# The input streams of a 17-tap convolution, laid out with the graphs innermost

## The diff under test

The tiles h_hi, h_lo and h_sum hold their columns by place (node pair) and then by graph, where before they held them by graph and then by place. h1 is written in that order too: its ReLU reads PSUM in jumps of one graph. A tap's operand is then one unbroken run of columns. The products leave PSUM in the same order as they went in, and the instructions that read PSUM (conv_odd, conv_even, take_q) turn it back to graph order in their access patterns. No instruction is added or removed.

```diff
-        h_hi = sb("h_hi", [3, Q, PHW], F32R)
-        h_lo = sb("h_lo", [3, Q, PHW], F32R)
-        h_sum = sb("h_sum", [H])
+        h_hi = sb("h_hi", [3, PHW, Q], F32R)
+        h_lo = sb("h_lo", [3, PHW, Q], F32R)
+        h_sum = sb("h_sum", [PHASE, Q])
...
-        def phases_q(tile):
-            return tile.rearrange("p (q c r) -> p r q c", q=Q, r=2)
+        def by_place(ap):
+            return ap.rearrange("p (q n) -> p n q", q=Q)
+        def places(tile):
+            return tile.rearrange("p (n q) -> p n q", q=Q)
+        def place_phases(tile):
+            return tile.rearrange("p (c r q) -> p r c q", r=2, q=Q)
+        def by_graph_phase(ps):
+            return ps.rearrange("p (c q) -> p q c", q=Q)
...
-            return tile[:, :, :, PAD // 2:PAD // 2 + PHASE]
+            return tile[:, :, PAD // 2:PAD // 2 + PHASE]
...
-                    mm = split_product(ps, unit, h_hi[:, src, :, j:j + width], h_lo[:, src, :, j:j + width], j == 0, j == count - 1)
+                    mm = split_product(ps, unit, h_hi[:, src, j:j + width], h_lo[:, src, j:j + width], j == 0, j == count - 1)
...
-                act.activation(h1[:, :], ps_2[:, :], ACT.Relu, bias=aff[:, 2:3], scale=aff[:, 0:1]).then_inc(s_h1, 1)
+                act.activation(places(h1[:, :]), by_place(ps_2[:, :]), ACT.Relu, bias=aff[:, 2:3], scale=aff[:, 0:1]).then_inc(s_h1, 1)
...
-                act.copy(inside(h_hi)[:, 0:2], phases_q(h1[:, :])).then_inc(s_h1hi, 1)
+                act.copy(inside(h_hi)[:, 0:2], place_phases(h1[:, :])).then_inc(s_h1hi, 1)
...
-                act.copy(inside(h_hi)[:, 2], h_sum[:, :].rearrange("p (q c) -> p q c", q=Q)).then_inc(s_hshi, 1)
+                act.copy(inside(h_hi)[:, 2], h_sum[:, :, :]).then_inc(s_hshi, 1)
...
-                act.activation(conv_q[:, :, :].rearrange("p q c -> p (q c)"), ps_r[:, 0:Q * WIDE],
+                act.activation(conv_q[:, :, :], by_graph_phase(ps_r[:, 0:Q * WIDE]),
...
-                dve.tensor_tensor(h_sum[:, :], phases(h1[:, :])[:, 0, :], phases(h1[:, :])[:, 1, :], ALU.add).then_inc(s_hs, 1)
+                dve.tensor_tensor(h_sum[:, :, :], place_phases(h1[:, :])[:, 0], place_phases(h1[:, :])[:, 1], ALU.add).then_inc(s_hs, 1)
...
-                dve.scalar_tensor_tensor(out=conv[:, H:W], in0=ps_n[:, H:W], scalar=aff[:, 1:2], in1=x2T_b[:, H:W],
+                dve.scalar_tensor_tensor(out=by_graph(conv[:, H:W]), in0=by_graph_phase(ps_n[:, H:W]), scalar=aff[:, 1:2], in1=by_graph(x2T_b[:, H:W]),
...
-                dve.scalar_tensor_tensor(out=conv[:, 0:H], in0=ps_n[:, 0:H], scalar=aff[:, 1:2], in1=conv[:, 0:H],
+                dve.scalar_tensor_tensor(out=by_graph(conv[:, 0:H]), in0=by_graph_phase(ps_n[:, 0:H]), scalar=aff[:, 1:2], in1=by_graph(conv[:, 0:H]),
...
-                pool.tensor_tensor(inside(h_lo)[:, 0:2], phases_q(h1[:, :]), inside(h_hi)[:, 0:2].bitcast(F32), ALU.subtract).then_inc(s_h1lo, 1)
+                pool.tensor_tensor(inside(h_lo)[:, 0:2], place_phases(h1[:, :]), inside(h_hi)[:, 0:2].bitcast(F32), ALU.subtract).then_inc(s_h1lo, 1)
```

More of the change, by code:

```diff
@@ L990, in low_h1 @@
                 free(dve, s_conv2ps, g)
-                dve.tensor_tensor(inside(h_lo)[:, 0:2], phases_q(h1[:, :]), inside(h_hi)[:, 0:2].bitcast(F32), ALU.subtract).then_inc(s_h1lo, 1)
+                dve.tensor_tensor(inside(h_lo)[:, 0:2], place_phases(h1[:, :]), inside(h_hi)[:, 0:2].bitcast(F32), ALU.subtract).then_inc(s_h1lo, 1)
             def sum_h1(g):
@@ L1030, in conv_odd @@
                 free(dve, s_convlo, g)
-                dve.scalar_tensor_tensor(out=conv[:, H:W], in0=ps_n[:, H:W], scalar=aff[:, 1:2], in1=x2T_b[:, H:W],
+                dve.scalar_tensor_tensor(out=by_graph(conv[:, H:W]), in0=by_graph_phase(ps_n[:, H:W]), scalar=aff[:, 1:2], in1=by_graph(x2T_b[:, H:W]),
                                          op0=ALU.mult, op1=ALU.add).then_inc(s_zodd, 1)
-                dve.scalar_tensor_tensor(out=conv[:, 0:H], in0=ps_n[:, H:W], scalar=aff[:, 4:5], in1=x2T_b[:, 0:H],
+                dve.scalar_tensor_tensor(out=by_graph(conv[:, 0:H]), in0=by_graph_phase(ps_n[:, H:W]), scalar=aff[:, 4:5], in1=by_graph(x2T_b[:, 0:H]),
                                          op0=ALU.mult, op1=ALU.add).then_inc(s_zp, 1)
@@ L1252, in low_sum @@
                 free(pool, s_conv2ps, g)
-                pool.tensor_tensor(inside(h_lo)[:, 2], h_sum[:, :].rearrange("p (q c) -> p q c", q=Q), inside(h_hi)[:, 2].bitcast(F32),
+                pool.tensor_tensor(inside(h_lo)[:, 2], h_sum[:, :, :], inside(h_hi)[:, 2].bitcast(F32),
                                    ALU.subtract).then_inc(s_hslo, 1)
```

## The computation

```python
h = _bn(_conv1d(xc, conv1_w, 0), bn1_g, bn1_b, bn1_m, bn1_v)
h = jax.nn.relu(h)
h = _bn(_conv1d(h, conv2_w, 8), bn2_g, bn2_b, bn2_m, bn2_v)
x_conv = jnp.transpose(jax.nn.relu(h + xc), (0, 2, 1))
...
x_in = jnp.concatenate([x_conv, x_nmp], axis=-1)
gi = x_in @ w_ih.T + b_ih
```

## Baseline

| what | before |
|---|---|
| time, median of 3 runs | 144.5 us (144.1 to 145.46) |
| the profiled execution: time, span of its slowest core | 145.6 us, 143.7 us |
| TensorE matmul busy in that span | 128.6 us (89%) |
| VectorE, ScalarE, GpSimd busy | 95.1, 82.8, 81.0 us |
| matmuls of the second convolution, 256 columns wide | 3 lines of the helper, 72 each |
| matmuls of the second convolution, 264 columns wide | 3 lines of the helper, 32 each |

### Its profile

The page is one execution under the profiler, slowest core; times in us unless marked ns, Lnnn a source line. Parts: engine busy times, 40 slices in busy tenths (PEclk is TensorE's granted clock), DMA queues, the critical chain, the costliest instruction groups (busy, mean ns, idle before and its releaser), DMA issues. The chain is left out here.

```text
span 143.7 us, 2777 instructions; the slowest of 8 cores (139.6 to 143.7 us)
## 1 busy us (share of the span) xinstructions
PE 128.6 (89%) x829; PEld 113.2 (79%) x829; DVE 95.1 (66%) x332; ACT 82.8 (58%) x193; POOL 81.0 (56%) x158
## 2 busy tenths in 40 slices
PE   5998989889999999999999999999999999956600
PEld 4585584669997988899998899998889999955500
DVE  3105747697679975999833589575588847588660
ACT  3325463679773886860579674377684098173522
POOL 8260187107999894318892038835833892641742
PEclk9999955999999999999999999999999999996555
DMA  2899997000000000000000000000001001001002
GB/s 47 178 259 293 317 367 294 2 5 0 2 2 5 0 0 0 0 7 0 0 0 0 5 0 0 0 5 5 0 0 73 0 7 73 0 0 73 2 0 73
DMA packets 2610, 7.52 MB, mean 52 GB/s; under 512 B 546, under 2 KB 1059, under 8 KB 2083
## 3 DMA queue, kind: packets, MB, share of 16 engines
q1 hardware_dynamic: 2448, 7.34, 16.4%
q10 hardware_dynamic: 148, 0.02, 0.1%
HBM read 6.31 MB, written 1.05 MB: 51 GB/s over the span
## 5 line engine op out<-in xcount | busy, mean ns | idle before, releaser
L1215 POOL TENSOR_TENSOR rstd<-var,half 128x4 f32<-128x4 f32 (+2 forms) x22 | 19.7, 897 | 19.2 <-DVE var L900 18.6
L405 PE MATMUL ps_n<-h_hi,w_hi 128*128 128x256 f32 x72 | 21.2, 295 | 0.4 <-DVE h_lo L991 0.4
L406 PE MATMUL ps_n<-h_lo,w_hi 128*128 128x256 f32 x72 | 20.5, 285 | 0.0
L407 PE MATMUL ps_n<-h_hi,w_lo 128*128 128x256 f32 x72 | 20.5, 285 | 0.0
L817 ACT ACTIVATE x<-res,shift,rstd 128x128 f32<-128x128 f32 x39 | 16.2, 487 | 5.4 <-POOL shift L1226 5.3
L405 PEld LDWEIGHTS ps_n<-h_hi,w_hi 128*128 128x128 f32 x72 | 13.6, 189 | 0.6 <-issue 0.5
L406 PEld LDWEIGHTS ps_n<-h_lo,w_hi 128*128 128x128 f32 x72 | 13.6, 189 | 0.1
L407 PEld LDWEIGHTS ps_n<-h_hi,w_lo 128*128 128x128 f32 x72 | 13.6, 189 | 0.0
L884 DVE BATCH_NORM_STATS2 stats<-res 128x6 f32<-128x128 f32 x48 | 10.7, 281 | 1.8 <-POOL res L1299 1.4
L412 PE MATMUL ps<-ones_tile 128*128 128x512 f32 x24 | 10.5, 563 | 1.4 <-DVE ones_tile L911 1.4
L405 PE MATMUL ps_r<-h_hi,w_hi 128*128 128x264 f32 x32 | 9.7, 304 | 0.0
(11 more groups left out here) (281 smaller groups left out, 408.5 us busy)
## 6 DMA issues: line engine op xcount, KB each, us to landing
inputs<-in_inputs SPq DMA_DIRECT2D x3, 1024.0 KB, 15.6
staging<-in_conv SPq DMA_DIRECT2D x1, 1152.0 KB, 12.2
out<-x SPq DMA_DIRECT2D x3, 256.0 KB, 2.0
staging<-in_gates SPq DMA_DIRECT2D x1, 576.0 KB, 13.1
inputs<-in_inputs SPq DMA_DIRECT2D x1, 512.0 KB, 6.0
inputs<-in_inputs SPq DMA_DIRECT2D x2, 256.0 KB, 8.4
matrices<-in_matrices SPq DMA_DIRECT2D x1, 256.0 KB, 8.6
out<-x SPq DMA_DIRECT2D x1, 128.0 KB, 1.7
```

The costliest lines, as they stand in the source:

```text
L405: pe.matmul(ps, wh, hi, start=start, stop=False)
L406: pe.matmul(ps, wh, lo, start=False, stop=False)
L407: return pe.matmul(ps, wl, hi, start=False, stop=stop)
L1215: pool.tensor_tensor(rstd[i][:, c], var[i][:, c], half[:, 0:b - a], ALU.pow).then_inc(s_rstd[i], 1)
```

## A guess before measuring

The prediction took TensorE to bound the kernel where the change acts; 144.5 - 1.4 (unbroken operands) + 0.2 (wait in the first group) = 143.3 us, with a range of 142.2 to 145.2 us.

## On the chip

The edit saved 0.59% of the run time.

The changed kernel takes 143.43 us (median of 20 runs, 143.09 to 144.94) where the kernel before takes 144.57 us (20 runs, 144.1 to 145.85). The ratio is 0.9941 with a 95% interval of 0.9914 to 0.9967: 0.85 us less, with bounds of 0.48 and 1.24 us. That is a gain clear of the measurement's noise, and under 1%. Twelve of the 20 runs of the changed kernel lie from 143.09 to 143.81 us and eight from 144.75 to 144.94, so its median stands for the lower cluster, and the two medians lie 1.14 us apart.

The account below looks back on a forecast made before the run.

Parts of the forecast that it names:

- TensorE as the bound: TensorE is busy all the time from 66 to 76 and 84 to 98 us, mostly with matmuls reading h_hi and h_lo.
- The price of the layout, 4.6 ns a matmul and 1.4 us in all: Second convolution: 312 matmuls each lose 4.6 ns (0.122 against 0.118 us between starts), so 1.4 us comes off TensorE.
- the breaks: Second convolution's streamed operands: the 4.6 ns a matmul were put down to four runs in place of one unbroken run.
- where a run begins: Milder rival, second convolution: breaks cost nothing, 4.6 ns has another reason such as this; time near 144.6 us; no separate chance.
- As nothing idles there, off the end: Second convolution: the 1.4 us taken off TensorE should come in full off the kernel's end.
- 0.2 us allowed for the first group: First group: the taps wait for the chain of ReLU and splits, so 0.2 us was added.
- PSUM reads at the same cost: PSUM reads in front of the result move as many elements as before, so they should cost the same.
- The strong rival: ReLU and splits slow by 0.7 us in each of four groups, taps wait: 145.9 us; no separate chance.

## Looking back

### Why the prediction was right, and where it was off

The main cause: four separate runs of 64 or 66 columns, most of them off 16-byte boundaries, cost TensorE about 4 ns a matmul, 1.17 us over the 294 direct steps between the matmuls of the 17-tap convolution (the taps). The new layout, unbroken and with every start on a boundary, takes that away. TensorE then comes early to places where it must wait for another engine, and gives back 0.62 us at the transposes of two tiles from GpSimd (vl and vr) and 0.14 us at matmuls that read ScalarE's x; other steps came some 0.1 us shorter, and 0.53 us reach the end. With only the matmuls' operand made one run and all other engines left as they were, a core's steps between taps took 0.92 us less and its time from first tap to end 0.77 us less.

- *What bounds the kernel.* The prediction read TensorE as the bound, from stretches in which it was busy all the time. That held in the main: in the five kernels whose steps between taps took 0.4 to 1.2 us less, the end came 0.3 to 1.1 us earlier.
- *The price of the layout, 4.6 ns a matmul and 1.4 us in all.* Read from the distance between starts of strided taps and unbroken gate products. The change measured 4.3 ns for 256 columns, 3.5 for 264, 4.0 ns in the mean over direct steps; by these 1.2 us for 312 matmuls. The term was a little too large, since 264-column matmuls gain less.
- *The reason, "the breaks".* Half right. With four runs kept but all on 16-byte boundaries, 256-column matmuls stepped at 117.8 ns, as with one run. With rows of 76 columns, they took 118.2 ns when the shift kept the runs on the boundary and 125.0 when it didn't. One run of 256 columns that starts off the boundary took 118.7. So with 256 columns it is breaks off the boundary that cost, and "where a run begins", which the prediction named as a milder rival, is a condition of the price. With 264 columns it is a price of its own: one unbroken run took about 121 ns on the boundary and 124 off it, where the whole gain was 3.5. The new layout mends both at once, since a shift by one place is four columns, 16 bytes. The Trainium skill, on its page "SBUF — State Buffer" in the section on Door 1, says that SBUF has lines of 16 bytes and that an access which crosses to a new line pays. The runs agree in part: 68 lines touched in place of 64 cost 6.8 ns with rows of 76 columns, but the kernel before, with 66 lines at even shifts and 68 at odd ones, took about 122 ns at both.
- *"As nothing idles there, off the end".* This is the step that failed. It took a fully busy TensorE for one that nobody could make wait. Of the 1.17 us, 0.37 were lost again at one place, the step into the transposes of vl and vr in the third group, 0.15 in the steps into those of the first and second group, 0.10 in the steps just behind them, and 0.14 about 11 us behind the first tap, where TensorE came 0.14 us early to the x that ScalarE ended at the same time as before (within 0.02 us). In the third group GpSimd had ended vr 0.52 us ahead of TensorE's turn in the kernel before; in the changed kernel TensorE came to the turn 0.48 us earlier, and GpSimd finished 0.33 us later than before, because two short instructions of it, 0.24 and 0.23 us long, took 0.80 and 0.54 us beside VectorE instructions with two inputs in SBUF. With GpSimd's work for this turn put ahead of a longer instruction, the low part of a sum, that wait was gone and a core took 110.00 us from first tap to end in place of 110.54; the same swap in the kernel before changed nothing (111.06 and 111.07). The Trainium skill states the rule on the page "SBUF — State Buffer", section "Who interferes with whom": a VectorE instruction with two SBUF inputs contends with a GpSimd instruction that reads SBUF. The traces agree: the 0.80 us instruction ended only 0.1 us behind VectorE's 0.67 us one.
- *0.2 us allowed for the first group.* It did not come. The splits got no slower (the high part fell from 667 to 623 ns, the low part on GpSimd from 1316 to 1282), and the wait before the first tap fell by 0.05 us.
- *PSUM reads at the same cost, and no slower ReLU.* Right: 474 to 477 ns for the three reads of VectorE against 472 to 476 before, 780 ns against 778 for the ReLU that reads PSUM in jumps of one graph. The strong rival, a ReLU of twice the length, had nothing to it.

The predicted gain, 1.2 us, lies near the difference of the medians, 1.14 us, and at the far side of the interval of 0.48 to 1.24. The traces say 0.53 us from first tap to end. So the forecast time was met in part by luck: a price set somewhat too high, waits of 0.76 us that weren't foreseen and an allowance of 0.2 us that wasn't needed are all small against the scatter of the runs. The time is not evidence for each step.

### What to carry to other kernels

Read the distance between starts of matmuls with the same column count and different access patterns in one trace: it prices an operand's layout before anything is built. Lay a streamed operand out so that it is one run and starts on 16 bytes, or so that each run starts and ends on 16 bytes (64 columns of four bytes in rows whose length is a multiple of four, if the shifts are multiples of four too). When a fully busy engine gets faster, look in the next transposes and products for the producer that ends just ahead of them, since its slack is what the gain will be taken from.

### What the runs showed of the hardware that was not expected

- Three breaks in a 256-column operand are free on 16-byte boundaries (117.8 ns a step against 118.0 unbroken) and cost 6.8 ns with all four runs off them (125.0 against 118.2 in the same kernel). Why the kernel before, where two of four runs are off at even shifts and all four at odd ones, takes about 122 ns at both stays open.
- One unbroken run of 264 columns that starts off a 16-byte boundary costs TensorE about 3 ns (124 against 121), one of 256 columns 0.6 (118.7 against 118.1). Why the width matters was not tried.
- Some 45 ns more in one GpSimd instruction decide over 0.33 us. Its low part of a sum took about 690 ns in the kernels with rows of 74 columns and 732 to 740 ns with the new layout or rows of 76 columns. In all three kernels with the longer one and the order unchanged, a short instruction 0.94 us behind it started 0.02 to 0.05 us ahead of a VectorE instruction with two inputs in SBUF and took 0.79 to 0.81 us; in the three with the shorter one it started 0.07 to 0.08 us ahead and took 0.23 to 0.24 us, on all 8 cores of each. Why that instruction takes 45 ns more was not tried.
- ScalarE reads 512 elements of PSUM at the same speed in jumps of 128 elements as in order (780 and 778 ns).
